# Attention row sums by GpSimd additions in place of TensorE products with ones

## The edit

GpSimd adds the 32 slices of `PT` of a block into an f32 tile, one addition after another; a small product with ones then sums that tile over partitions, as it did before. The product of |W| with ones goes from slot 12 to slot 13 of block 0, while VectorE's own sum stays in slot 12. Block 1's maximum rows use bank 4 instead of 7. The diff, cut to its core:

```diff
+ROW_BANK = (7, 4, 7, 7)
...
-        ssum = sb("ssum", [128, 512])
+        ssum = [sb(f"ssum{p}", [128, 512]) for p in range(2)]
...
-            e.memset(sel[:], 1.0 / 32.0).then_inc(g_init, 1)
+            e.memset(sel[:], 1.0).then_inc(g_init, 1)
...
+            def row_sums(n):
+
+                acc = ssum[n % 2][:]
+                if n >= 2:
+                    e.wait_ge(t_sr, n - 1)
+                for kb in range(1, NT):
+                    e.wait_ge(a_exp, NT * n + kb + 1)
+                    if kb >= 2:
+                        e.wait_ge(g_sum, (NT - 1) * n + kb - 1)
+                    first = PT[n % 2][:, 0:512] if kb == 1 else acc
+                    e.tensor_tensor(out=acc, in0=first, in1=PT[n % 2][:, 512 * kb:512 * kb + 512],
+                                    op=OP.add).then_inc(g_sum, 1)
+
+            row_sums(0)
             e.wait_ge(v_ws, 1)
             for j in range(DC):
                 e.tensor_scalar(out=xs[j], in0=xs[j], scalar1=wst[:, 2:3], scalar2=MAGIC,
...
+            for n in range(1, NB):
+                row_sums(n)
...
-            def row_sums(n):
-                e.wait_ge(t_sum, n + 1)
-                e.tensor_copy(out=ssum[:], in_=pb[7][:]).then_inc(v_ss, 1)
...
                     if k == WTOT_SLOT:
+                        weight_sum()
+                    if k == WTOT_SLOT + 1:
                         weight_scale()
...
                 if n >= 2 and kb == 0:
                     e.wait_ge(t_pv, DC * (n - 1))
-                    e.wait_ge(t_sum, n - 1)
+                    e.wait_ge(g_sum, (NT - 1) * (n - 1))
...
-            def sums(n):
+            def sum_rows(n):
+                e.wait_ge(g_sum, (NT - 1) * (n + 1))
                 if n == 0:
                     e.wait_ge(v_s1, len(S1_ALL))
-                elif n < 3:
-                    e.wait_ge(v_rows, n + 2)
                 else:
+                    e.wait_ge(v_rows, min(n + 2, NB))
                     e.wait_ge(v_rinv, n)
-                for r in range(8):
-                    for q in range(4):
-                        last = e.matmul(pb[7][32 * q:32 * q + 32, :], ones32[:],
-                                        PT[n % 2][:, 512 * (4 * r + q):512 * (4 * r + q) + 512],
-                                        start=(r == 0), stop=(r == 7))
-                last.then_inc(t_sum, 1)
-
-            def sum_rows(n):
-                e.wait_ge(v_ss, n + 1)
                 for r in range(4):
-                    last = e.matmul(pb[7][:, r:r + 1], ssum[:, 128 * r:128 * r + 128], sel[:], start=True, stop=True)
+                    last = e.matmul(pb[7][:, r:r + 1], ssum[n % 2][:, 128 * r:128 * r + 128], sel[:], start=True, stop=True)
                 last.then_inc(t_sr, 1)
...
                         if slot == 9:
                             rows(1)
-                            e.wait_ge(v_rows, 2)
-                        if slot == 31:
-                            sums(0)
-                    if k == WTOT_SLOT:
+                    if k == WTOT_SLOT + 1:
                         e.wait_ge(v_wsum, 1)
+                        e.wait_ge(v_rows, 2)
                         e.matmul(pb[4][:, 0:1], onesf[:], wst[:, 0:1], start=True, stop=True).then_inc(t_wtot, 1)
...
-                    if n >= 1 and slot == 4:
-                        sums(n)
```

More of the change, by code:

```diff
@@ L128, in build_nc @@
         ident = sb("ident", [128, 128], BF16)
-        ones32 = sb("ones32", [128, 32], BF16)
         onesf = sb("onesf", [128, 128])
@@ L181, in build_nc @@
         t_st, a_exp, t_pv, a_ot = sem("t_st"), sem("a_exp"), sem("t_pv"), sem("a_ot")
-        t_sum, v_ss, t_sr, v_rinv = sem("t_sum"), sem("v_ss"), sem("t_sr"), sem("v_rinv")
+        g_sum, t_sr, v_rinv = sem("g_sum"), sem("t_sr"), sem("v_rinv")
         a_wabs, v_wsum, t_wtot, v_ws, a_wq = (sem("a_wabs"), sem("v_wsum"), sem("t_wtot"), sem("v_ws"),
@@ L209, in _ @@
                     e.wait_ge(t_pv, 3 * DC)
-                    e.wait_ge(t_sum, 3)
+                    e.wait_ge(g_sum, 3 * (NT - 1))
                     for r in range(4):
@@ L232, in _ @@
                             base=0, pattern=[[-1, 128]], channel_multiplier=1).then_inc(g_init, 1)
-            e.memset(ones32[:], 1.0).then_inc(g_init, 1)
             e.memset(onesf[:], 1.0).then_inc(g_init, 1)
-            e.memset(sel[:], 1.0 / 32.0).then_inc(g_init, 1)
+            e.memset(sel[:], 1.0).then_inc(g_init, 1)
             e.memset(eps[:], 1e-5).then_inc(g_init, 1)
+            e.wait_ge(g_init, 5)
+            e.memset(xkT[64:66, :], 1.0).then_inc(g_init, 1)
             e.wait_ge(g_init, 6)
-            e.memset(xkT[64:66, :], 1.0).then_inc(g_init, 1)
-            e.wait_ge(g_init, 7)
             e.memset(xqT[64:66, :], 0.0).then_inc(g_init, 1)
@@ L306, in rows @@
                 e.wait_ge(t_rows, n + 1)
-                e.tensor_copy(out=xqT[64:66, 512 * n:512 * n + 512], in_=pb[7][64:66, :]).then_inc(v_rows, 1)
+                e.tensor_copy(out=xqT[64:66, 512 * n:512 * n + 512], in_=pb[ROW_BANK[n]][64:66, :]).then_inc(v_rows, 1)
             both = 0
@@ L329, in _, with weight_sum, weight_scale @@
             rows(0)
-            def weight_scale():
+            def weight_sum():
                 e.wait_ge(a_wabs, DC)
                 e.reduce_sum(out=wst[:, 0:1], in_=asum8[:], axis=AX).then_inc(v_wsum, 1)
+            def weight_scale():
                 e.wait_ge(t_wtot, 1)
@@ L462, in _ @@
                             negmax(3)
-                        if slot == 31:
-                            row_sums(0)
                     if k == WTOT_SLOT:
+                        weight_sum()
+                    if k == WTOT_SLOT + 1:
                         weight_scale()
@@ L470, in _ @@
                         rows(n + 1)
-                    if n >= 1 and slot == 4:
-                        row_sums(n)
                     if k == LAST - 22:
@@ L519, in evict_kq @@
                           mul=1.0 / 32.0).then_inc(a_kq, 1)
-            e.wait_ge(g_init, 8)
+            e.wait_ge(g_init, 7)
             rstd_of(0)
@@ L660, in rows @@
                     t = 4 * n + r
-                    last = e.matmul(pb[7][64:66, 128 * r:128 * r + 128], HL[:, 2 * t:2 * t + 2], ident[:],
+                    last = e.matmul(pb[ROW_BANK[n]][64:66, 128 * r:128 * r + 128], HL[:, 2 * t:2 * t + 2], ident[:],
                                     start=True, stop=True)
```

## What the kernel has to compute

```python
# x: (4, 4096, 1024); Q, K: (64, 1024); VO, weight: (1024, 1024)
h = layernorm(x)
scores = (h @ Q.T) @ (h @ K.T).T / sqrt(1024)
x = x + softmax(scores, axis=2) @ (h @ VO)
z = layernorm(x)
w_scale = mean(abs(weight)) + 1e-8
w_q = clip(round(weight / w_scale), -1, 1)
a_scale = max(abs(z), axis=-1) + 1e-8
a_q = round(clip(z / a_scale * 127, -128, 127))
x = x + (a_q @ w_q.T) * (w_scale * a_scale / 127)
```

## The kernel as it stood

| what | value |
|---|---|
| median time of 3 runs | 521.68 us (518.99 to 522.18) |
| profiled execution's own time | 518.39 us |
| its span, slowest core | 516.9 us |
| TensorE products busy | 458.0 us (89%) |
| VectorE busy | 265.2 us (51%) |
| ScalarE busy | 196.9 us (38%) |
| GpSimd busy | 86.7 us (17%) |
| chain that ended last | PE 74%, issue 7%, ACT 6%, DVE 6%, DMA 6% |

### Its profile

The page is one execution under the profiler, slowest core; times in us unless marked ns, Lnnn a source line. Parts: engine busy times, 40 slices in busy tenths (PEclk is TensorE's granted clock), DMA queues, the critical chain, the costliest instruction groups (busy, mean ns, idle before and its releaser), DMA issues.

```text
span 516.9 us, 8306 instructions; the slowest of 8 cores (510.4 to 516.9 us)
## 1 busy us (share of the span) xinstructions
PE 458.0 (89%) x2626; PEld 242.9 (47%) x2674; DVE 265.2 (51%) x504; ACT 196.9 (38%) x336; POOL 86.7 (17%) x47
## 2 busy tenths in 40 slices
PE   0277686699899999999999999999999999999965
PEld 0244343244344444444444544444466677667722
DVE  3877974478587743332506252432416345755082
ACT  0688986267626561333232223333230111112030
POOL 5897883000084000000000000000000000000000
PEclk9987788699999999999999999999999999999988
DMA  7987676900000000002020101202020521111002
GB/s 211 319 289 247 211 255 160 201 3 1 0 2 1 1 1 1 1 1 82 0 82 41 42 23 60 74 10 81 1 82 0 224 104 44 60 61 43 1 41 82
DMA packets 11737, 40.65 MB, mean 79 GB/s; under 512 B 1200, under 2 KB 1200, under 8 KB 11696
## 3 DMA queue, kind: packets, MB, share of 16 engines
q1 hardware_dynamic: 10512, 37.75, 21.2%
q0 software_dynamic: 1184, 2.36, 2.8%
HBM read 34.08 MB, written 8.39 MB: 82 GB/s over the span
## 4 chain that ended last, share of the span: by engine, by line
PE 74%; issue 7%; ACT 6%; DVE 6%; DMA 6%; DVEq 0%; POOLq 0%; SPq 0%; ACTq 0%
PE pb L679 32%; PE pb L778 8%; PE pb L733 7%; PE pb L690 6%; PE pb L671 6%; PE pb L652 5%; PE pb L643 3%; ACT PT L511 3%; PE pb L634 3%; DMA y<-hx 2%; DMA hx<-xb 2%; DMA PT<-xb 2%; PE pb L704 1%; PE pb L759 1%; DVE pmax L291 1%
## 5 line engine op out<-in xcount | busy, mean ns | idle before, releaser
L679 PE MATMUL pb<-PT,xn 128*128 128x512 bf16 x745 | 191.8, 380 | 3.0 <-DVE xqT L307 0.9
L543 ACT ACTIVATE PT<-pb 128x512 bf16<-128x512 f32 x128 | 74.3, 598 | 142.7 <-PE pb L671 142.7
L679 PEld LDWEIGHTS pb<-PT,xn 128*128 128x128 bf16 x768 | 74.6, 98 | 92.5 <-issue 10.7
L291 DVE TENSOR_REDUCE pmax<-pb 128x1 f32<-128x512 f32 x128 | 85.5, 688 | 32.0 <-PE pb L652 31.9
L363 DVE SCALAR_TENSOR_TENSOR hx<-pb,rinv,hx 128x512 f32<-128x512 f32 x24 | 16.9, 747 | 103.2 <-PE pb L733 81.8
L690 PE MATMUL pb<-PT,xn 128*128 128x256 bf16 x512 | 59.0, 273 | 0.0
L258 POOL TENSOR_SCALAR PT<-PT,tst 128x1024 f32<-128x1024 f32 x1 | 1.1, 1122 | 335.3 <-DVE tst L426 335.3
L634 PE MATMUL pb<-ident,xn 128*128 128x128 bf16 x256 | 25.0, 259 | 35.2 <-ACT xn L503 18.5
L733 PE MATMUL pb<-VOc,OT 128*128 128x512 bf16 x232 | 53.7, 379 | 0.4
L690 PEld LDWEIGHTS pb<-PT,xn 128*128 128x128 bf16 x512 | 49.9, 98 | 8.2
L652 PE MATMUL pb<-xkT,xqT 66*128 66x512 bf16 x128 | 50.3, 397 | 1.7 <-ACT xqT L518 0.9
(11 more groups left out here) (90 smaller groups left out, 351.4 us busy)
## 6 DMA issues: line engine op xcount, KB each, us to landing
PT<-xb SPq DMA_DIRECT2D x30, 512.0 KB, 6.4
hx<-xb SPq DMA_DIRECT2D x18, 512.0 KB, 3.6
y<-hx SPq DMA_DIRECT2D x12, 512.0 KB, 2.6
PT<-wt SPq DMA_DIRECT2D x8, 512.0 KB, 5.0
VOc<-vo POOLq DMA_DIRECT2D x1, 2048.0 KB, 23.4
y<-PT SPq DMA_DIRECT2D x3, 512.0 KB, 2.6
y<-PT SPq DMA_DIRECT2D x2, 256.0 KB, 2.4
KQT<-kq POOLq DMA_DIRECT2D x1, 256.0 KB, 9.4
```

Of the source, the lines that this page charges most:

```text
L291: e.reduce_max(out=pmax[:, NG * t + j:NG * t + j + 1], in_=pb[S1_BANK[s]][:], axis=AX).then_inc(v_s1, 1)
L543: e.activation(out=PT[n % 2][:, 512 * kb:512 * kb + 512], in_=pb[2 + kb % 2][:], func=AF.Exp).then_inc(a_exp, 1)
L679: last = e.matmul(pb[c % 2][:], xn[:, 1024 * kb + 128 * c:1024 * kb + 128 * c + 128], PT[n % 2][:, 512 * kb:512 * kb + 512], start=(kb == ...
```

## Forecast, written ahead of the run

TensorE was taken to bound the kernel from block 0's value products to the end. Sums with ones (7.3 us) and two waits (0.94 and 1.01 us) give 9.2 us saved: 513 us predicted, from 509.5 to 521.

## Timing with the edit

Faster: a run takes 1.5% less time than it did.

| | before | changed |
|---|---|---|
| median time | 521.61 us | 512.09 us |
| ratio to before (95% interval) | | 0.985 (0.981 to 0.988) |
| span, slowest core | 516.9 us | 509.8 us |
| TensorE products busy | 458.0 us | 451.0 us |
| VectorE busy | 265.2 us | 268.6 us |

The medians differ by 9.5 us. The ratio is an estimate of its own and not the quotient of the medians: it stands for 8.0 us of 521.61, from 6.2 to 9.9. Ratios and averages in this text leave out the few runs in which the cores of one die showed a lower clock and the time was 9 to 14% longer. The profile of the changed kernel: busy time and instructions of each engine, and its slices.

The account below looks back on a forecast made before the run.

Parts of the forecast that it names:

- the slices are 80 to 100% full to the end: From block 0's value products to the end, the page's slices show TensorE 80 to 100 per cent busy, bounding the kernel.
- The products with ones: TensorE, each block's sum with ones: 32 products in 1.91 us, 1.8 us without overlap, four times, 7.3 us saved.
- The two waits: TensorE in block 0: 0.94 us for block 1's maximum rows and 1.01 us before the |W| product go.
- The addition's price: GpSimd, 512 columns: 0.55 to 1.9 us plus some 0.15 us of handoff; in the middle 1.35 us.
- The slack in block 0: Block 0's 31 additions must end by about 148.3 us, 1.63 us each; expected near 140 us, stalling nothing.
- way to slower: Block 0's additions take 2.05 us each with handoff, ending at 161 us; slower by over 1% had chance 0.12.
- the slow case: Block 0's late chain makes TensorE stand about 11 us against 7.3 us saved in the sums; time near 525 us.

## Review

### Why the prediction was right

The main cause is that TensorE, which is full from block 0 until shortly before the end, lost work and waits, while the additions that replace the work run wholly beside it. The median went from 521.61 to 512.09 us; the ratio, 0.985 (0.981 to 0.988), stands for 8.0 us. The average span of all cores over all runs fell by 9.2 us (standard error 0.5). The forecast was 513 us, from a sum of 9.2 us: 7.3 us of products and 1.95 us of waits. That the medians differ by 9.5 us, so near the sum, is partly luck, as the ratio's interval reaches from 6.2 to 9.9 us; the two terms below were measured each by itself. The forecast's reading that the slices are 80 to 100% full to the end does not hold for the last two, the last 26 us, which show 6 and 5 tenths; nothing that was removed stood there.

**The products with ones: forecast 7.3 us.** Each block's 32 products took 1.91 us in one stretch of TensorE's stream. With these sums moved to GpSimd and both waits left in, the time from the first exponential of block 0 to the start of block 3 (median of the eight cores) fell from 284.5 to 278.7 us. That is 5.8 us for three of the four groups, 1.9 us each, against 1.8 forecast. The fourth lies behind that stretch: in the changed kernel block 3's value products ran for 105.4 us from the first to the last instead of 107.7, 2.3 us less, where that group's row gives 2.07 us up to the next product. The average span with the sums moved alone fell by 7.9 us (standard error 0.4). So this term was a few tenths too small; what makes up these tenths is not shown.

**The two waits: forecast 1.95 us.** TensorE stood 0.94 us for block 1's maximum rows to leave bank 7, and 1.01 us for VectorE's sum over |W|. With these two removed from the old kernel and nothing else changed, the same stretch fell by 2.2 us, and the time went from 520.67 to 518.64 us, ratio 0.9964 (0.994 to 0.9987). The few tenths over the sum are overlap: TensorE's products overlap in the rows, a wait breaks that, and the idle time in a row leaves it out. From start to start the two waits cost 1.01 and 1.17 us, 2.18 together. Later gates did not take the gain back.

**The addition's price: forecast 1.35 us with its handoff, between 0.7 and 2.05.** It took 1.154 us, and 1.29 us with the handoff. On the changed kernel's slowest core the chain of block 0 ended 42.3 us after the first exponential (141.7 less 99.4 us), where some 43 us were forecast (140 less 96.7 us). The Trainium skill's "GPSIMD Engine Reference", section 3.1, gives 4,497 ns for such an addition of 2,048 f32 elements a partition; a quarter of it is 1.12 us by estimate. This case's 1.154 us, with one input in bf16, agrees. The range, taken from one-input rows, was wide because the nearest rows differed by a factor of 3.4: GpSimd's normalising pass, with bf16 output and two operands per partition, takes 3.78 us for 1,024 columns, while its weight scaling takes 1.12 us.

**The slack in block 0.** Behind the chain the weights are rounded, and block 1's exponentials wait for their space. The forecast was that TensorE does not stand as long as the chain of 31 additions ends within 51.6 us of the first exponential (148.3 less 96.7 us on the slowest core of the kernel before), 1.63 us for each addition. In the changed kernel the chain ended 42.7 us after it on core 4 (136.6 less 93.9 us), and GpSimd then still waited 3.5 us for the weight scale. With 16 further additions put into block 0 the chain ended at 154.8 us on a core whose first exponential came at 91.4, and TensorE stood 12.11 us. So, if the stall shrinks with the chain one for one, the end that costs nothing is 154.8 less 12.1, 142.7 us, 51.3 us after the first exponential. The forecast's way to slower, a chain that ends too late, exists and was 8.6 us away.

**The cost of missing that slack was the part set too low.** The forecast priced the slow case at the stall alone. With the 16 additions more, the stretch to block 3 grew by 15.1 us, of which 12.1 is the stall. Behind it TensorE's granted clock was 0.50, its 1.2 GHz level, and the next slot took 6.0 us (159.10 to 165.08 us) where the changed kernel took 3.0 us for the same slot. Here this made the stall a quarter dearer. That the clock is low behind an idle TensorE is what the Trainium skill says in "TensorE: Matmul & The Clock Gate", Part 1. The trace agrees.

**Contention on VectorE was not in the forecast and cost nothing that can be measured.** VectorE's busy time rose by 3.4 us although it lost four copies of 0.68 us. With 30 of 31 additions left out, VectorE's scaling of the hidden rows went back to 753 ns, and the stretch to block 3 took the same 276.4 us; the whole time, 510.35 us beside 512.09, is not clear of noise.

What stays open: the total time alone gives the change 6.2 to 9.9 us (521.61 times 0.0119 and 0.0189); the start of block 0 alone shifts by 8.5 us between cores and profiled executions. It does not split the gain either: with the sums moved and the waits kept the total was 511.69 us, not to be told from 512.09. The split into 5.8 and 2.2 us rests on one profiled execution of each kernel, eight cores in each. The average spans over all runs bear it out within their errors: 7.9 us (0.4) for the sums alone, 1.8 us (0.4) for the waits alone, 9.2 us (0.5) for both.

### What to carry to other kernels

When an idle engine takes over work of a full one, price three things apart: the work that leaves the full engine's stream, the earliest gate that waits for the idle engine's new chain, and the distance between the chain's end and that gate. Here the distance was 8.6 us in the first block, so 143 us of GpSimd's time could replace about 8 us of TensorE's and cost nothing. And where start times scatter, compare an inner stretch from one event to another on every core, and the average span of all cores over many runs, before you split a gain of two microseconds.

### What the runs showed of the hardware

GpSimd's two-input additions hold up some VectorE instructions and not others. VectorE's 128x1024 f32 scaling went from 753 ns to between 752 and 1,565 ns on one core. Its median of 1,016 ns lies between two groups: on the eight cores of the changed kernel the 48 scalings that no addition touched took 752 to 755 ns, and the 48 that began while an addition ran took 1,276 to 1,569 ns. All of the latter ended 548 to 553 ns after that addition ended, though they had begun from 134 to 429 ns into it: they were held until it was over. A copy of four columns a partition went from 172 ns to as much as 1,106 ns. VectorE's statistics pass over the hidden rows (680 ns before, 678 after) and its maxima from PSUM (688 and 689 ns) kept their times; one statistics pass began 13 ns into an addition and ended 461 ns before the addition did.

The Trainium skill's "GPSIMD Engine Reference", section 1, says that GpSimd's SBUF interfaces are shared with VectorE, with contention for VectorE instructions in a two-port mode or with two SBUF inputs. The trace agrees in that only some forms were longer; whether the scaling and the copy, which have one input, ran in such a mode no row shows. By how much a single one may be stretched is the measured part, less than one addition's 1.15 us in every case here: 1,565 less 753 is 0.81 us, and 1,106 less 172 is 0.93 us.
